# Top-32 attention with relative positions: both penalties of a head as ScalarE ramps, and limits, negated maxima and band fills on GpSimd

### Which function is being tuned?

```python
scores = einsum('bhid,bhjd->bhij', q, k) * SCALE
scores = scores + einsum('bhid,ijd->bhij', q, rel_k[clip(i - j, -64, 64) + 64])
threshold = top_k(scores, 32)[0][..., -1:]
attn = softmax(where(scores < threshold, -inf, scores), axis=-1)
v_curr, res = v, 0
for i in range(3):
    a_v = einsum('bhij,bhjd->bhid', attn, v_curr)
    if i == 0:
        a_v = a_v + einsum('bhij,ijd->bhid', attn, rel_v)
    v_curr = a_v
    res = res + sigmoid(alphas)[i] * v_curr
x = x + res @ Wout.T + bout          # then x = x + ffn(layernorm(x))
```

### What was edited?

VectorE's `penalise` is gone: ScalarE makes both halves of the penalty as ramps, one for each row block, with a limit of two columns. The scaled limits and the negated maxima are made by GpSimd instead of ScalarE. The 63 columns on either side of the band (copies of its edge) are filled by GpSimd from the band in SBUF instead of by ScalarE from PSUM; the semaphore `band_saved` now counts the two band copies of a pair, and the band's store waits for the new `band_filled`. In GpSimd's slot the clip goes to before the penalty of the odd head. ScalarE takes the exponential of the even head ahead of the copy of the odd head's transposes and of the values.

```diff
--- before.py
+++ after.py
@@ -33,7 +33,6 @@
     PAIRS = B * NP
     HEADS = 2 * PAIRS
     LOW = -3.0e38
-    PENALTY = 1.0e30
     STEEP = 2.0 ** 64
     WIN = 192
     FILL = MAXREL - 1
@@ -95,7 +94,7 @@
         work = [sb(f"work{t}", [P, 2, N]) for t in range(T)]
         pen = [sb(f"pen{i}", [P, T, N]) for i in range(2)]
         nmax = [sb(f"nmax{i}", [P, T]) for i in range(2)]
-        limit = [sb(f"limit{i}", [P, 1]) for i in range(2)]
+        limit = [sb(f"limit{i}", [P, T]) for i in range(2)]
         rsum = [sb(f"rsum{i}", [P, T]) for i in range(2)]
         rinv = [sb(f"rinv{i}", [P, T]) for i in range(2)]
         a_sb = [sb(f"a_sb{i}", [P, T, N]) for i in range(3)]
@@ -137,13 +136,12 @@
         dve_p, row_stats, var_done, std_done = sem("dve_p"), sem("row_stats"), sem("var_done"), sem("std_done")
         xn_done, xnT_ready, xnT_saved = sem("xn_done"), sem("xnT_ready"), sem("xnT_saved")
         qk_ready, qk_saved = sem("qk_ready"), sem("qk_saved")
-        p_ready, band_saved = sem("p_ready"), sem("band_saved")
+        p_ready, band_saved, band_filled = sem("p_ready"), sem("band_saved"), sem("band_filled")
         band_out = [sem(f"band_out{i}") for i in range(2)]
         skew_in = [sem(f"skew_in{i}") for i in range(4)]
         s_ready, s_saved, s_added = sem("s_ready"), sem("s_saved"), sem("s_added")
         top_step, nmax_done = sem("top_step"), sem("nmax_done")
-        pen_done, pen_added = sem("pen_done"), sem("pen_added")
-        limit_done, ramp_done = sem("limit_done"), sem("ramp_done")
+        limit_done, ramp_done, pen_added = sem("limit_done"), sem("ramp_done"), sem("pen_added")
         exp_done, rinv_done, normed = sem("exp_done"), sem("rinv_done"), sem("normed")
         diag_out = [sem(f"diag_out{i}") for i in range(DRING)]
         diag_in = [sem(f"diag_in{i}") for i in range(DRING)]
@@ -242,7 +240,7 @@
                     fetch_diagonals(2 * q - 2)
                 if on(q + 2):
                     p = q + 2
-                    sp.wait_ge(band_saved, 4 * (p + 1))
+                    sp.wait_ge(band_filled, p + 1)
                     for g in (2 * p - 4, 2 * p - 3):
                         ring(sp, skew_in, g)
                     dst = bass.AP(band_d[p % 2].tensor, 0, [[2 * ROW, P], [ROW, 2], [DYN + P, T], [1, DYN]])
@@ -285,9 +283,29 @@
                 near = bass.AP(s_sb[g % 4][:].tensor, 0, [[T * N, P], [N + MAXREL, T], [1, WIN]])
                 nc.gpsimd.tensor_tensor(near, near, skew[p % 2][:, g % 2, :, :], ALU.add).then_inc(s_added, 1)
 
+            def negative_max(g):
+                pool.wait_ge(top_step, 14 * g + 2)
+                reach(pool, exp_done, T * (g - 1))
+                nc.gpsimd.tensor_scalar(nmax[g % 2][:], top8[g % 2][:, :, 0], -1.0, 1.0, ALU.mult,
+                                        ALU.mult).then_inc(nmax_done, 1)
+
+            def scale_limit(g):
+
+                pool.wait_ge(top_step, 14 * (g + 1))
+                reach(pool, ramp_done, T * (g - 1))
+                nc.gpsimd.tensor_scalar(limit[g % 2][:], top8[g % 2][:, :, TOPK - 1], STEEP, 1.0, ALU.mult,
+                                        ALU.mult).then_inc(limit_done, 1)
+
+            def fill_band(p):
+
+
+                pool.wait_ge(band_saved, 2 * (p + 1))
+                edges = bass.AP(band[p % 2][:].tensor, FILL, [[2 * T * DYN, P], [T * DYN, 2], [2 * P - 1, 2], [0, FILL]])
+                beyond = bass.AP(band[p % 2][:].tensor, 0, [[2 * T * DYN, P], [T * DYN, 2], [FILL + 2 * P, 2], [1, FILL]])
+                nc.gpsimd.tensor_scalar(beyond, edges, 1.0, 1.0, ALU.mult, ALU.mult).then_inc(band_filled, 1)
+
             def add_penalty(g):
-                pool.wait_ge(pen_done, g + 1)
-                pool.wait_ge(ramp_done, g + 1)
+                pool.wait_ge(ramp_done, T * (g + 1))
                 nc.gpsimd.tensor_tensor(s_sb[g % 4][:], s_sb[g % 4][:], pen[g % 2][:], ALU.subtract).then_inc(pen_added, 1)
 
             def normalise(g):
@@ -306,14 +324,22 @@
 
             def slot(q):
                 if on(q - 1):
+                    scale_limit(2 * q - 1)
+                if on(q - 2):
+                    clip_block(q - 2)
+                if on(q):
+                    negative_max(2 * q)
+                if on(q - 1):
                     add_penalty(2 * q - 1)
+                if on(q + 2):
+                    fill_band(q + 2)
                 if on(q):
                     add_skew(2 * q + 1)
-                if on(q - 2):
-                    clip_block(q - 2)
                 if on(q - 1):
                     normalise(2 * q - 1)
                 if on(q):
+                    scale_limit(2 * q)
+                    negative_max(2 * q + 1)
                     add_penalty(2 * q)
                 if on(q + 1):
                     add_skew(2 * q + 2)
@@ -361,18 +387,13 @@
                 reach(act, r3_ready, 2 * (p - 3))
                 nc.scalar.copy(aT[p % 4][:, g % 2, :, :].rearrange("p c n -> p (c n)"), ps_a[:]).then_inc(t_saved, 1)
 
-            def negative_max(g):
-                act.wait_ge(top_step, 14 * g + 2)
-                nc.scalar.mul(nmax[g % 2][:], top8[g % 2][:, :, 0], -1.0).then_inc(nmax_done, 1)
-
             def ramp(g):
 
-                act.wait_ge(top_step, 14 * (g + 1))
-                nc.scalar.mul(limit[g % 2][:], top8[g % 2][:, 1, TOPK - 1:TOPK], STEEP).then_inc(limit_done, 1)
                 act.wait_ge(limit_done, g + 1)
                 reach(act, pen_added, g - 1)
-                nc.scalar.activation(pen[g % 2][:, 1, :], s_sb[g % 4][:, 1, :], ACT.Relu, bias=limit[g % 2][:, 0:1],
-                                     scale=-STEEP).then_inc(ramp_done, 1)
+                for t in range(T):
+                    nc.scalar.activation(pen[g % 2][:, t, :], s_sb[g % 4][:, t, :], ACT.Relu, bias=limit[g % 2][:, t:t + 1],
+                                         scale=-STEEP).then_inc(ramp_done, 1)
 
             def exponent(g):
                 act.wait_ge(pen_added, g + 1)
@@ -395,17 +416,12 @@
                                          scale=1.0).then_inc(qk_saved, 1)
                     nc.scalar.activation(k_sb[p % 3][:], ps_qk[:, N:2 * N], ACT.Identity, bias=kcol[:, hp:hp + 1],
                                          scale=SCALE).then_inc(qk_saved, 1)
-                if on(q):
-                    negative_max(2 * q)
                 if on(q + 2):
                     p = q + 2
                     ring(act, band_out, p - 2)
                     for h in range(2):
                         act.wait_ge(p_ready, 2 * p + h + 1)
                         nc.scalar.copy(band[p % 2][:, h, FILL:FILL + 2 * P], ps_p[h][:, 0:2 * P]).then_inc(band_saved, 1)
-                        dst = bass.AP(band[p % 2][:].tensor, h * T * DYN, [[2 * T * DYN, P], [FILL + 2 * P, 2], [1, FILL]])
-                        nc.scalar.copy(dst, ps_p[h][:, 0:2 * P:2 * P - 1].unsqueeze(2).to_broadcast([P, 2, FILL])
-                                       ).then_inc(band_saved, 1)
                 if on(q - 1):
                     exponent(2 * q - 1)
                 if on(q - 1):
@@ -441,15 +457,13 @@
                         nc.scalar.activation(r1T[p % 3][:, t * P:(t + 1) * P], ps_r1[:, t * P:(t + 1) * P], ACT.Identity,
                                              bias=rcol[:, hp, t:t + 1], scale=1.0).then_inc(r1_saved, 1)
                 if on(q):
-                    negative_max(2 * q + 1)
+                    exponent(2 * q)
                 if on(q - 1):
                     p = q - 1
                     save_aT(2 * q - 1)
                     act.wait_ge(v_ready, p + 1)
                     reach(act, r1_ready, 2 * (p - 1))
                     nc.scalar.copy(v_sb[p % 2][:].rearrange("p t d -> p (t d)"), ps_v[:, 0:N]).then_inc(v_saved, 1)
-                if on(q):
-                    exponent(2 * q)
                 if on(q - 2) or on(q - 3):
                     i = q - 2
                     a, e = (0 if on(q - 2) else 1), (2 if on(q - 3) else 1)
@@ -537,13 +551,6 @@
 
             STEPS = T * (2 * ROUNDS - 1)
 
-            def penalise(g):
-
-                dve.wait_ge(top_step, STEPS * (g + 1))
-                reach(dve, pen_added, g - 1)
-                nc.vector.tensor_scalar(pen[g % 2][:, 0, :], s_sb[g % 4][:, 0, :], top8[g % 2][:, 0, TOPK - 1:TOPK],
-                                        PENALTY, ALU.is_lt, ALU.mult).then_inc(pen_done, 1)
-
             def divide(g):
                 dve.wait_ge(exp_done, T * (g + 1))
                 reach(dve, normed, T * (g - 1))
@@ -562,8 +569,6 @@
                             dve.wait_ge(top_step, step - T + 1)
                         nc.vector.max(m[:, t, 8 * n:8 * n + 8], src).then_inc(top_step, 1)
                         step += 1
-                    if n == 0 and g > 0:
-                        penalise(g - 1)
                     if n < ROUNDS - 1:
                         for t in range(T):
```

(7 more changed lines are left out.)

### Where does the old version spend its time?

The page is one execution under the profiler, slowest core; times in us unless marked ns, Lnnn a source line. Parts: engine busy times, 40 slices in busy tenths (PEclk is TensorE's granted clock), DMA queues, the critical chain, the costliest instruction groups (busy, mean ns, idle before and its releaser), DMA issues.

```text
span 770.7 us, 20653 instructions
## 1 busy us (share of the span) xinstructions
PE 666.6 (86%) x5736; PEld 525.8 (68%) x5736; DVE 722.4 (94%) x2960; ACT 620.8 (81%) x2005; POOL 467.4 (61%) x600
## 2 busy tenths in 40 slices
PE   5366988999999999989999899989999899987775
PEld 3254766777777777777777777777777777765664
DVE  4799999999999999999999999999999999999335
ACT  3577888889888898888988889888898888987531
POOL 1367776656666566666666666666666666666302
PEclk9779999999999999999999999999999999999996
DMA  7445434454545445454454544444455454542201
GB/s 211 127 123 137 125 119 139 125 139 127 149 121 146 137 129 146 126 143 119 147 151 122 144 123 142 143 128 138 122 152 147 118 147 118 152 141 84 58 1 55
DMA packets 147296, 98.70 MB, mean 128 GB/s; under 512 B 9584, under 2 KB 146928, under 8 KB 147056
## 3 DMA queue, kind: packets, MB, share of 16 engines
q1 hardware_dynamic: 146880, 97.31, 44.2%
q10 hardware_dynamic: 304, 0.08, 0.0%
HBM read 45.59 MB, written 51.77 MB: 126 GB/s over the span
## 4 chain that ended last, share of the span: by engine, by line
DVE 83%; issue 9%; PE 5%; ACT 1%; POOL 1%; DMA 0%; DVEq 0%; ACTq 0%; POOLq 0%
DVE top L563 39%; DVE work L571 35%; DVE pen L544 5%; DVE rinv L550 1%; PE ps_y L756 1%; PE ps_p L741 1%; PE ps_p L816 1%; PE ps_d L727 1%; DVE stats L588 1%; PE ps_qk L672 0%; DMA x_sb<-in_x 0%; DVE x_sb L581 0%; POOL s_sb L291 0%; ACT a_sb L384 0%; DVEq L176 0%
## 5 line engine op out<-in xcount | busy, mean ns | idle before, releaser
L563 DVE MAX8 top<-work 128x8 f32<-128x256 f32 x768 | 285.3, 414 | 0.0
L291 POOL TENSOR_TENSOR s_sb<-s_sb,pen 128x512 f32<-128x512 f32 x128 | 163.3, 1276 | 87.8 <-DVE pen L544 87.3
L296 POOL TENSOR_SCALAR a_sb<-a_sb,rinv 128x256 f32<-128x256 f32 x256 | 119.1, 478 | 152.7 <-DVE rinv L550 152.7
L571 DVE MATCH_REPLACE8 work<-top,work 128x256 f32<-128x256 f32 x512 | 206.3, 412 | 0.0
L741 PE MATMUL ps_p<-aT,rows 128*64 128x256 f32 x1024 | 124.9, 384 | 31.5 <-issue 29.2
L384 ACT ACTIVATE a_sb<-s_sb,nmax 128x256 f32<-128x256 f32 x256 | 132.3, 537 | 17.7 <-POOL s_sb L291 17.6
L286 POOL TENSOR_TENSOR s_sb<-s_sb,skew 128x384 f32<-128x384 f32 x128 | 128.4, 1004 | 21.3 <-DMA skew<-band_scratch 21.3
L741 PEld LDWEIGHTS ps_p<-aT,rows 128*64 128x64 f32 x1024 | 78.9, 136 | 62.9 <-issue 43.2
L571 DVE MATCH_REPLACE8 work<-top,s_sb 128x256 f32<-128x256 f32 x256 | 103.2, 412 | 0.0
L659 PE MATMUL ps_a<-ident,a_sb 128*128 128x128 f32 x512 | 85.0, 289 | 19.6 <-POOL a_sb L296 19.6
L563 DVE MAX8 top<-s_sb 128x8 f32<-128x256 f32 x256 | 94.6, 412 | 3.5 <-POOL s_sb L286 3.5
(11 more groups left out here) (111 smaller groups left out, 1398.8 us busy)
## 6 DMA issues: line engine op xcount, KB each, us to landing
skew<-band_scratch SPq DMA_DIRECT2D x128, 192.0 KB, 2.7
diag_scratch<-a_sb SPq DMA_DIRECT2D x128, 192.0 KB, 3.0
band_scratch<-band SPq DMA_DIRECT2D x64, 382.0 KB, 4.8
diag<-diag_scratch SPq DMA_DIRECT2D x128, 128.0 KB, 2.3
wqkv<-in_wqkv SPq DMA_DIRECT2D x1, 1152.0 KB, 7.7
x_sb<-in_x SPq DMA_DIRECT2D x4, 256.0 KB, 4.8
out<-xn SPq DMA_DIRECT2D x2, 512.0 KB, 3.2
wout<-in_wout SPq DMA_DIRECT2D x1, 512.0 KB, 5.9
```

Of the source, the lines that this page charges most:

```text
L291: nc.gpsimd.tensor_tensor(s_sb[g % 4][:], s_sb[g % 4][:], pen[g % 2][:], ALU.subtract).then_inc(pen_added, 1)
L296: nc.gpsimd.tensor_scalar(a_sb[g % 3][:, t, :], a_sb[g % 3][:, t, :], rinv[g % 2][:, t:t + 1], 1.0, ALU.mult, ALU.mult).then_inc(normed, 1)
L563: nc.vector.max(m[:, t, 8 * n:8 * n + 8], src).then_inc(top_step, 1)
L571: nc.vector.match_replace(work[t][:, n % 2, :], m[:, t, 8 * n:8 * n + 8], src, LOW).then_inc(top_step, 1)
```

### How long did it take before?

| what | value |
|---|---|
| time, median of 3 (lowest to highest) | 773.36 us (773.08 to 775.84) |
| profiled execution, its own time / its span | 772.6 us / 770.7 us |
| mean granted TensorE clock | 0.976 of full speed |
| busy, whole span: VectorE / TensorE / ScalarE / GpSimd | 722.4 / 666.6 / 620.8 / 467.4 us |
| busy in the stretch 400 to 500 us: VectorE / TensorE / ScalarE / GpSimd | 99.97 / 92.70 / 88.63 / 65.35 us |
| start of a head's search to start of the next head's, VectorE, two heads in a row | 407.81, 413.11 us |
| reciprocals in the same stretch start at | 407.08, 412.38 us |
| exponential: 256 columns / reading of its sum | 537 ns / 224 ns |
| GpSimd: addition of the skewed scores, 128x384 / clip, 128x256 | 1004 ns / 731 ns |
| GpSimd: product by the mask, 128x128 / fill of 128x8 | 300 ns / 104 ns |

### Did it help?

The edit saved 2.9% of the run time.

The changed kernel takes 752.7 us (median of 4; 747.2 to 754.5), where the kernel before takes 773.2 us: a ratio of 0.971, with a 95% interval of 0.966 to 0.976. It is faster by about 20 us. Its times are spread over 7 us, those of before over 3.

A forecast was written before the change was run, and what follows sets the result against it. The prediction took VectorE to bound the stage of the heads: 32 us off its order, less 7 us of stops, was given as 25 to 30 us gained. It forecast 746 us, 80% between 736 and 763.

The forecast's parts named there:

- VectorE's place in the order: On VectorE: the penalty occupies 0.25 us of its order per head; removing it over 128 heads gains 32 us.
- the rest of the change only makes room: ScalarE's load stays level; GpSimd takes four operations of 0.2 us and a 0.5 us fill per pair in idle time.
- The cost of the stops: Some stops between engines, 5 to 10 us in sum, taken off the 32 us: 25 to 30 us gained.
- the loop of engines: Normalise, limit, two ramps, subtraction, two exponentials, reciprocal and six handovers make about 5.0 us, against VectorE's 5.05 us a head.
- The strongest way to the other side: The loop between engines, with ScalarE's copies, takes over at about 5.4 us a head: 786 us; slower had 0.09.

### Why was the prediction right in sign and size, and which step missed?

**VectorE's place in the order: right.** The prediction put the gain at 0.25 us for each of 128 heads, 32 us, by the distance of two starts and not by the 0.33 us that the instruction lasts. Measured: an undisturbed head went from 5.30 to 5.035 us, which is 33.6 us over 127 heads. This is the main cause of the drop from 773.2 to 752.7 us. It was shown by putting only the first half of the penalty back on VectorE while GpSimd's clip (its product of the transposed weights and a mask) also stood in its old place: 772.8 us against 773.2 us before, with the limits, negated maxima, fills and earlier exponential of the change left in.

**That the rest of the change only makes room: right, and needed.** It was said that ScalarE's load stays level and that GpSimd has the idle time. ScalarE's busy time went from 620.8 to 617.3 us, GpSimd's from 467.4 to 536.5 us. By themselves the moved operations give nothing, as the run just named shows: a head took its old 5.30 us there. But with the ramps alone, everything else as before, the kernel took 761.8 us: VectorE stopped 0.40 us once a pair for the exponential of the even head, and a pair took 10.57 us. With the small operations moved, but the exponential still behind the two copies, it took 760.9 us and an undisturbed pair 10.35 us. Of the runs made, only those with the exponential ahead of the copies reach 10.07 us a pair.

**The cost of the stops: the step that missed.** The prediction took 5 to 10 us for stops, 7 in its sum, and put them down to the loop normalise, limit, ramps, subtraction, exponential, reciprocal. Its sum also slipped: 32 less 7 is 25 us and not 25 to 30, and 746 us leaves room for only about 5 us of stops. Measured was 14.2 us of extra time more than before, in an execution of 754.5 us, which is why the median came out at 752.7 and not at 746 us. That 752.7 us still lies in the range of 736 to 763 us is in part luck, as the larger part of the stops has a cause that the prediction doesn't name. This larger part, 11.9 us from head 50 on, comes from the transfers. Diagonals go out to memory and come back skewed, and SyncE issues all transfers of a pair in one order, each fetch only after its own store has landed. In the kernel before a pair takes 10.6 us and VectorE never stopped for this chain. In the changed kernel, at 10.07 us, the odd head's diagonals slip later over several pairs, until TensorE stands before their transposes, ScalarE before the copy of what TensorE makes, and VectorE at last before the reciprocal. The largest case, in the timeline of the changed kernel:

```profile
623.44 0.59 SPq L247 DMA_DIRECT2D band_scratch<-band  x1
...
624.12 0.58 SPq L221 DMA_DIRECT2D diag_scratch<-a_sb  x1
...
629.18 0.36 SPq L228 DMA_DIRECT2D diag<-diag_scratch  x1
...
631.53 0.63 PE L720 MATMUL ps_d<-ident,diag 128*128 128x128 f32 x4 [2.81 <-issue]
...
632.20 0.58 ACT L433 COPY diagT<-ps_d 128x512 f32<-128x512 f32 x1 [2.06 <-PE ps_d L720]
...
632.68 1.08 ACT L439 COPY s_sb<-ps_s 128x512 f32<-128x512 f32 x2
...
633.63 0.93 ACT L395 ACTIVATE pen<-s_sb,limit 128x256 f32<-128x256 f32 x2
...
634.64 1.27 POOL L309 TENSOR_TENSOR s_sb<-s_sb,pen 128x512 f32<-128x512 f32 x1 [3.19 <-ACT pen L395]
...
637.26 0.17 DVE L557 RECIPROCAL rinv<-rsum 128x2 f32<-128x2 f32 x1 [2.42 <-ACT a_sb L405]
```

The fetch (629.18) goes out 5.06 us after the store, and 2.35 us later the transposes start; the ramps, whose limit GpSimd had ready at 631.07, stand in ScalarE's order behind the copy of the diagonals and wait until 633.63. The profile calls TensorE's 2.81 us "issue"; that it is the diagonals was shown by a kernel whose transposes read a constant tile and wait for no transfer: 741.4 us, no stop from 300 to 680 us (its result lacks the term of the diagonals). That the order of the issues decides it was shown by moving the 1.0 us of the two skew fetches (they bring the scores by relative position) behind the even head's store, into the wait for its landing: 741.9 us, no stop either, and all the work done. Since either run removes these stops with the loop of engines untouched, that loop alone doesn't cause them.

**Half of the loop's story stands.** The loop was sized at about 5.0 us against 5.05 for a head, and it is in fact just in time: in an undisturbed pair the even head's sum is there 0.07 us before the reciprocal's turn (290.27 and 290.34 us):

```profile
290.08 0.19 ACT L405 ACTIVATION_READ_ACCUMULATOR a_sb<-s_sb,nmax 128x1 f32 x1
...
290.34 0.15 DVE L557 RECIPROCAL rinv<-rsum 128x2 f32<-128x2 f32 x1
```

What it costs is the 10.6 us in heads 4 to 17, where GpSimd has seven extra operations of 1.3 to 1.9 us in its order. VectorE waits 1.57 us at three heads and 0.94 us at four, and does so too in the two kernels without the late stops. That the seven operations cause these waits is read from their place in the timeline; no run left them out. The kernel before lost 8.6 us at the same heads, most of it in another way: there VectorE's own penalty met these operations and lasted 1.2 to 1.8 us. So only 2.0 us of this is a loss of the change. It can be read in the timeline of the kernel before:

```profile
106.47 1.27 POOL L330 TENSOR_TENSOR x_sb<-x_sb,bout 128x512 f32<-128x512 f32 x1
...
106.69 1.20 DVE L544 TENSOR_SCALAR pen<-s_sb,top 128x256 f32<-128x256 f32 x1
```

**Why the drift.** Two things that the traces show, neither tried apart from the other; the cause of the drift itself stays open. A pair became 0.53 us shorter than before while the chain of transfers did not: with the exponential moved back, the same chain at 10.35 us a pair kept up. And once the even fetch is late, the band's store, 382 KB, goes out right ahead of the odd head's store. In the changed kernel this was so in 40 of 61 pairs (less than 0.8 us apart), and the odd fetch followed its store by 4.65 us in the mean; in the other 21 pairs by 3.50 us. Before, it was so in 1 pair of 61. Lateness thus seems to lengthen the landing that it waits for.

The period of 10.07 us is not enough by itself. In the kernel whose transposes wait for no transfer, SyncE issued in the same order at 10.07 us a pair, and the chain fell behind only for a few pairs and caught up again: the odd head's store went out at most 0.44 us after its data were ready, and its fetch at most 5.10 us. In the changed kernel these were up to 5.57 and 9.59 us. So TensorE's waiting for the diagonals seems to be a part of the loop that makes them late, and no run shows by which way.

The strongest way to the other side, the loop taking over at 5.4 us a head, did not come about: in the kernel whose transposes wait for no transfer a pair took 10.07 us.

### What carries over to other kernels?

When the engine that sets the pace gets faster, recompute every ordered chain against the new period, and the queue that issues the transfers is one of them: in the 39 pairs of the changed kernel in which both stores went out late, the issues and landings took 10.57 us a pair in the mean, harmless where a pair takes 10.6 us and worth 11 us where it takes 10.07. Put issues that nobody is waiting for between a store and the fetch that needs its landing. Take a VectorE instruction's price from the distance of starts, and look at what GpSimd runs beside it before giving one engine or the other more to do.

### What did the runs show of the hardware?

- VectorE's single-source TENSOR_SCALAR (128x256, f32) is held up by a GpSimd operation already under way: 0.33 us alone, 0.82 us beside GpSimd's clip of 0.73 us, 1.20 us beside one of 1.27 us, 1.8 us beside ones of 1.9 us. One that starts 0.17 us after it does not lengthen it (0.33 us). MAX8 and MATCH_REPLACE8 beside the same operations kept their 0.41 us. Moving one GpSimd operation by a few places cost 26.4 us in this way. The Trainium skill, "SBUF — State Buffer", section "SBUF: two separate sides", says that VectorE in its two-port modes and GpSimd take a shared pair of ports as an exclusive lock for a whole instruction; the traces agree with the lock, as the instruction ended 0.14 us after the clip and 0.15 us after the operation of 1.27 us. That it ran in a two-port mode, no trace here shows.
- A store of 192 KB to memory, with the fetch of the same data issued as soon as it has landed, took in the changed kernel, from one issue to the other, 2.9 us in the mean for the even head, right behind two fetches of 192 KB, and 3.5 us for the odd one, or 4.7 us right behind a store of 382 KB on the same queue. With the two fetches moved behind it the even head's took 2.1 us. The Trainium skill, "DMA: Bandwidth & Descriptors", section "Anatomy of one DMA — SWDGE (gpsimd) path", puts the fixed part of a transfer, for the path that GpSimd issues, at about 2 us, mostly the completion; the queue here is another one, and no run measured the fixed part by itself.
